# Reordering VectorE's step in the 16-head attentions of a four-layer chain, and more products without use on TensorE

### What is the reference?

```python
# x: (32, 128, 128) float32; ctx_1024: (32, 77, 128); four layers in a row, each an attention and a feed-forward
x = x + tanh(g_xattn[0]) * L0_xattn(layernorm(x), ctx)
x = x + tanh(g_ffn[0])   * L0_ffn(layernorm(x))
x = x + tanh(g_xattn[1]) * L1_xattn(layernorm(x), ctx, ctx)        # 16 heads of 8, biases
x = x + tanh(g_ffn[1])   * L1_ffn(layernorm(x))                    # 8 experts, top 2
x = x + tanh(g_xattn[2]) * L2_xattn(layernorm(x), ctx, mask)       # 4 heads, one key/value head, rope
x = x + tanh(g_ffn[2])   * L2_ffn(layernorm(x))                    # 8 experts, top 2
x = x + tanh(g_xattn[3]) * L3_xattn(layernorm(x), ctx, ctx, pos)   # 16 heads of 8, rope on the queries
x = x + tanh(g_ffn[3])   * L3_ffn(layernorm(x))                    # 8 experts that choose their tokens

def sixteen_heads(xn, ctx):                                        # per tile of 128 rows of x, 77 keys
    q, k, v = xn @ Wq.T + bq, ctx @ Wk.T + bk, ctx @ Wv.T + bv     # L3: q = rope(q)
    return softmax(q @ k.T / sqrt(8)) @ v @ Wo.T + bo              # in each of 16 heads
```

### What does the change do?

In `many_heads` VectorE adds the output projection to x right behind the reciprocal, ahead of the division and of the first maxima; if a tile is being scored in the step, the add also waits for its first half of scores. The first and second merge of the expert results, the placing of the next indices and the moments move behind the first maxima, the last of them behind the second maxima. TensorE gets five products of 512 columns without use in each first step of the pipelines, and in `few_heads` three products of 384 columns per step instead of two.

```diff
@@ many_heads, TensorE
                 r = rope and at(Q_ROW)
+                if k and not d:
+                    keep_busy(pe, g, pST[:, G - 1, :], 5)
                 if d:
@@ many_heads, VectorE (behind the reciprocal)
-                if n:
-                    dve.wait_ge(y_in[n.v], n.round * (16 * CHOICES) + 16 * CHOICES)
-                    takes(n, 0)
+                if o:
+                    dve.wait_ge(projected, o.n + 1)
+                    dve.wait_ge(biased, o.n + 1)
+                    if c:
+                        dve.wait_ge(scored, c.n * G + HALF)
+                    dve.scalar_tensor_tensor(tile_of(g.x, o.n), pS[:, 0, OUT], gate, tile_of(g.x, o.n), ALU.mult,
+                                             ALU.add).then_inc(added, 1)
                 if f:
                     dve.wait_ge(divided, f.n * 2 + 1)
                     dve.tensor_tensor(oT[:, f.two, :], pO[:, O], over[:, :], ALU.mult).then_inc(divided, 1)
                 if c:
                     dve.wait_ge(scored, c.n * G + HALF)
-                    if o:
-                        dve.wait_ge(projected, o.n + 1)
                     dve.wait_ge(max_turned, cnt(c.n - 1))
                     largest(c, 0)
                 if n:
-                    dve.wait_ge(merged, n.n * MERGES + 1)
-                    takes(n, 1)
-                if p:
-                    ...
-                if n:
-                    dve.wait_ge(merged, n.n * MERGES + 2)
+                    dve.wait_ge(y_in[n.v], n.round * (16 * CHOICES) + 16 * CHOICES)
+                    takes(n, 0)
                 if r:
                     ...
+                if n:
+                    dve.wait_ge(merged, n.n * MERGES + 1)
+                    takes(n, 1)
+                    dve.wait_ge(merged, n.n * MERGES + 2)
+                if p:
+                    ...
                 elif n:
                     carry()
                 if n:
                     dve.bn_stats(bn6[:, n.v, :], x_n).then_inc(merged, 1)
                     dve.wait_ge(merged, n.n * MERGES + 3)
-                if n and not o:
-                    carry()
-                if o:
-                    dve.wait_ge(projected, o.n + 1)
-                    dve.wait_ge(biased, o.n + 1)
-                    dve.scalar_tensor_tensor(tile_of(g.x, o.n), pS[:, 0, OUT], gate, tile_of(g.x, o.n), ALU.mult,
-                                             ALU.add).then_inc(added, 1)
-                if n:
-                    dve.bn_aggr(mv[:, n.v, :], bn6[:, n.v, :]).then_inc(merged, 1)
-                if n:
-                    dve.wait_ge(merged, n.n * MERGES + 4)
-                    dve.wait_ge(scaled, cnt(n.n - 3) * SCALES)
-                    dve.tensor_tensor(moments[:, n.v, :], mv[:, n.v, :], signs[:, :], ALU.mult).then_inc(merged, 1)
                 if o:
                     dve.wait_ge(added, o.n + 1)
                 if c:
                     dve.wait_ge(scored, c.n * G + G)
                     largest(c, 1)
-                elif o:
+                elif o or n:
                     carry()
+                if n:
+                    dve.bn_aggr(mv[:, n.v, :], bn6[:, n.v, :]).then_inc(merged, 1)
                 if o:
                     dve.bn_stats(tile_of(g.bn6, o.n), tile_of(g.x, o.n))
+                if n:
+                    dve.wait_ge(merged, n.n * MERGES + 4)
+                    dve.wait_ge(scaled, cnt(n.n - 3) * SCALES)
+                    dve.tensor_tensor(moments[:, n.v, :], mv[:, n.v, :], signs[:, :], ALU.mult).then_inc(merged, 1)
@@ few_heads, TensorE, score
-                for h in range(2):
+                for h in range(3):
                     keep_busy(pe, g, pS[:, h, :], 1, 384)
@@ few_heads, TensorE, step
+                if k and not c:
+                    keep_busy(pe, g, pS[:, 3, :], 5)
```

More of the change, by code:

```diff
@@ L1030, in step @@
                 if n:
-                    dve.wait_ge(merged, n.n * MERGES + 1)
-                    takes(n, 1)
-                if p:
-                    dve.wait_ge(merged, cnt(p.n - 3) * MERGES)
-                    dve.tensor_scalar(where[:, p.v, :], tile_of(g.slots2, p.n), 1.0, None, ALU.mult
-                                      ).then_inc(placed, 1)
-                if n:
-                    dve.wait_ge(merged, n.n * MERGES + 2)
+                    dve.wait_ge(y_in[n.v], n.round * (16 * CHOICES) + 16 * CHOICES)
+                    takes(n, 0)
                 if r:
@@ L1046, in step @@
                                           [P, 2, H, W]), ALU.mult).then_inc(turns, 1)
+                if n:
[3 more added lines that the diff above has]
+                if p:
+                    dve.wait_ge(merged, cnt(p.n - 3) * MERGES)
+                    dve.tensor_scalar(where[:, p.v, :], tile_of(g.slots2, p.n), 1.0, None, ALU.mult
+                                      ).then_inc(placed, 1)
                 elif n:
```

### Where does the old version spend its time?

How to read it: one execution, slowest core, us unless ns; L and a number is a source line. 1 busy time by engine, 2 the same in 40 slices (tenths; PEclk the granted TensorE clock), 3 DMA queues, 4 the chain that set the end, 5 groups by cost and what they waited for, 6 DMA issues and landing times. The chain is left out here.

```text
span 1529.2 us, 39416 instructions
## 1 busy us (share of the span) xinstructions
PE 1174.6 (77%) x13146; PEld 952.1 (62%) x13146; DVE 913.0 (60%) x2773; ACT 676.9 (44%) x1868; POOL 672.8 (44%) x1010
## 2 busy tenths in 40 slices
PE   3777969999845994999982899938998889653664
PEld 2556937777534994788861799935666666442332
DVE  4664646666674444676748799946555565477221
ACT  4764525554346441443525677723333333144221
POOL 1774432232126662755303644258655543000686
PEclk8997969999976997887975899967878899765898
DMA  4004000000013983211110666511000000230232
GB/s 125 16 10 151 1 9 9 7 7 5 2 56 121 279 269 88 52 42 38 29 56 0 191 192 187 160 38 32 20 20 22 18 12 4 105 90 5 39 45 32
DMA packets 105987, 98.75 MB, mean 65 GB/s; under 512 B 35404, under 2 KB 81292, under 8 KB 105068
## 3 DMA queue, kind: packets, MB, share of 16 engines
q1 hardware_dynamic: 91564, 74.78, 16.7%
q0 software_dynamic: 14272, 22.04, 6.9%
HBM read 75.58 MB, written 19.92 MB: 62 GB/s over the span
## 5 line engine op out<-in xcount | busy, mean ns | idle before, releaser
L833 PE MATMUL a_pS<-a_kS,a_qT 32*128 32x308 f32 x512 | 107.7, 496 | 46.0 <-DVE g_x L1057 42.3
L989 DVE TENSOR_REDUCE a_nmax<-a_pS 128x8 f32<-128x616 f32 x128 | 102.0, 797 | 67.1 <-PE a_pS L833 67.1
L954 ACT ACTIVATE a_exT<-a_pST 77x2048 f32<-77x2048 f32 x64 | 119.9, 1874 | 31.3 <-PE a_pST L859 31.3
L932 ACT ACTIVATE a_kT<-a_pF,g_b_l 128x77 f32<-128x77 f32 x64 | 20.9, 326 | 250.3 <-PE a_pF L850 236.4
L814 POOL TENSOR_TENSOR a_kS<-a_kT,a_quad 128x308 f32<-128x308 f32 x64 | 44.8, 700 | 133.1 <-ACT a_xT L940 125.9
L2115 POOL DMA_INDIRECT m2e_xg<-rows,m_index x71 | 67.6, 952 | 71.6 <-PE m2e_pX L2156 64.9
L833 PEld LDWEIGHTS a_pS<-a_kS,a_qT 32*128 32x128 f32 x512 | 42.7, 197 | 70.2 <-issue 36.9
L859 PE MATMUL a_pST<-a_qM,a_kS 32*77 32x128 f32 x2048 | 85.5, 283 | 1.1 <-DVE a_qM L1009 1.1
L2115 POOL DMA_INDIRECT m1e_xg<-rows,m_index x71 | 67.3, 947 | 33.2 <-PE m1e_pX L2156 24.6
L2164 PE MATMUL m1e_pU<-m1e_xT,m1e_w_up 128*128 128x128 f32 x568 | 78.4, 283 | 1.9 <-DVE m1e_hT L2238 1.9
L2164 PE MATMUL m2e_pU<-m2e_xT,m2e_w_up 128*128 128x128 f32 x568 | 76.6, 279 | 0.7 <-issue 0.7
(11 more groups left out here) (518 smaller groups left out, 3542.0 us busy)
## 6 DMA issues: line engine op xcount, KB each, us to landing
m2e_w_up<-in_up SPq DMA_DIRECT2D x71, 258.0 KB
m1e_w_up<-in_up SPq DMA_DIRECT2D x71, 256.0 KB
results<-m1e_y SPq DMA_DIRECT2D x71, 64.0 KB
results<-m2e_y SPq DMA_DIRECT2D x71, 64.0 KB
a_ctxT<-in_ctxT SPq DMA_DIRECT2D x96, 38.5 KB, 1.7
g_x<-in_x SPq DMA_DIRECT2D x2, 1024.0 KB, 6.7
g_down_swiglu<-in_down SPq DMA_DIRECT2D x2, 1024.0 KB, 7.8
g_down<-in_down SPq DMA_DIRECT2D x1, 2048.0 KB, 10.5
```

Source lines behind the costliest of these rows:

```text
L833: pe.matmul(pS[:, i, 0:J * S], group(qT, r)[:, c.v, :], group(kS, r)[:, c.v, :, :].rearrange("p j s -> p (j s)"), start=True, stop=True).t ...
L954: act.activation(exT[:, d.two, :].rearrange("s (q x) -> s q x", q=G), pST[0:S, :, :], ACT.Exp, scale=float(W) ** -0.5).then_inc(exped, 1)
L989: return dve.tensor_reduce(to, pS[:, :, 0:J * S].rearrange("p q (i j s) -> p q i j s", s=S, j=SIDE), AX.X, ALU.max, negate=True).then_inc( ...
```

### How fast was the old version?

| what | value |
| --- | --- |
| time, median of 3 runs | 1530.68 us (1524.78 to 1541.61) |
| profiled execution's own time, its span | 1531.03 us, 1529.2 us |
| busy: TensorE, VectorE, ScalarE, GpSimd | 1174.6, 913.0, 676.9, 672.8 us |
| granted TensorE clock, mean | 0.851 of full speed |
| layer 1 attention, by the scoring products of L833 | about 215 to 410 us |
| layer 2 attention, by the scoring products of L1185 | about 610 to 775 us |
| layer 3 attention, by the scoring products of L833 | about 1035 to 1315 us |

### What did the forecast say?

Layer 3's steps were taken as bounded by VectorE, whose late add kept TensorE idle for 1.57 us. Terms -44 (layer 3) + 5 (layer 1) - 7 (layer 2) - 2 (first steps) = -48 gave 1483 us, range 1458 to 1511.

### Faster or slower?

Faster: a run takes 3.9% less time than it did.

The changed kernel takes 1471.65 us (median of 4 runs, 1469.29 to 1473.62) where the kernel before took 1529.38 us beside it: a ratio of 0.961, 95% interval 0.9552 to 0.9668. The profiled execution spans 1467.5 us, 61.7 us less than the 1529.2 us of before, at a mean granted clock of 0.88 in place of 0.851.

A forecast was written before the change was run, and what follows sets the result against it.

The forecast's parts named there:

- The mechanism in layer 3: Layer 3: add ahead of maxima starts second scores 1.4 us earlier, moved merges fall under TensorE's weighing, clock stays up.
- 22 x 2.0 = 44 us: Layer 3: some 22 steps with an add, a scoring and a merge each get 2.0 us shorter, 44 us less.
- the 7.2: Layer 3: expected step length of about 7.2 us, where the mean before is 9.2, with TensorE idle a few tenths.
- Layer 1, forecast at 5 us slower: Layer 1: add now waits for first scores, second scores start about 0.2 us later in 28 steps, 5 us more.
- the first steps, forecast at 2 us less: First steps of the pipelines: the products added there were put at 2 us less.
- Layer 2, forecast at 7 us less: Layer 2: third product, mostly under an idle wait, should lift the clock from 0.79; about 7 us less.
- The way to be slower: Layer 1: idle 0.41 to 0.6 us drops clock, 36 us more; layer 3 gains less; about 1546 us; over 1% slower 0.05.

### Why was the prediction right, and which terms were off?

The main cause of the gain is the add of the output projection in layer 3's attention. Before, VectorE did it behind the first maxima, the second merge, the rotation and the statistics, and in 20 of 22 steps TensorE idled for 0.8 to 1.6 us until it might write the second half of scores; in the other two it ran so slowly, at the low clock, that it came late for the add. With VectorE's order changed and nothing else, layer 3's attention fell from 308.7 to 252.5 us, all of the 56.2 us that the whole change gained there; with only the add moved, and the products without use added, it fell to 258.5 us. With these products and the old order the kernel took 1529.5 us beside the 1530.1 of before.

- **The mechanism in layer 3 was forecast rightly:** the add's wait goes, the merges hide beside TensorE's second scores and its weighing, and the granted clock between 1110 and 1140 us goes from 0.78 to 1.00. Clock and wait can be told apart over the 22 steps that begin with VectorE's first reciprocal of the stage: 198.3 us before; 176.3 us with the wait kept and TensorE kept busy in it; 153.8 us with the add moved and the first merge still ahead of the maxima; 147.9 us with the whole change. So, taken off in this order, 22.0 us were the clock, 22.5 us the add's wait, 5.9 us the merges.
- **Its size was too small:** 22 x 2.0 = 44 us were forecast, for the 22 steps with an add, a scoring and a merge, from 9.2 us to about 7.2. These, which begin and end one step later than the 22 above, went from 9.15 to 6.72 us in the mean, 53.4 us in all. The term that was mis-sized is the 7.2: the forecast left TensorE idle for a few tenths of a us in each step, but after the change it was busy for 149.43 of 150 us, and its own work in a step takes 6.7 us at full clock. Another 1.5 us came from the eight steps behind them (46.9 us before, 45.4 after), which the sum had not counted, and 1.2 us lie ahead of the first reciprocal. No new wait arises in layer 3, since there the first scores are done before VectorE comes to the add (at 1122.03 and 1122.51 us in one step).
- **Layer 1, forecast at 5 us slower for a new wait on the first scores, was 7.0 us slower.** The wait is the forecast one: TensorE's idle time ahead of the second half went from 0.41 to 0.61 us, and the new order alone made layer 1 4.5 us slower (212.7 us beside 208.2). With the division put ahead of the add its steps were 6.0 us again instead of 6.2, since the division then fills VectorE's 0.35 us of waiting. The Trainium skill, "PSUM — Partial Sum Buffer", section "PSUM bank collisions raise a hardware error", says that two engines on the same bank and the same 32 partitions collide even at different columns; by it neither wait between the add and the scores of its bank can be dropped. Every run here kept these waits, so no run shows a collision.
- **The term that failed is the first steps, forecast at 2 us less.** In layer 1 three groups of products without use (2.31, 1.78 and 1.24 us) stand ahead of the first transposes. The first scores came 1.55 us later for them, the clock fell again behind them, and the first reciprocal came 2.5 us later, which is the rest of layer 1's 7.0 us. Without these products, and with all else of the change, the kernel took 1470.0 us beside 1471.7 with them, so they were worth nothing to the total.
- **Layer 2, forecast at 7 us less, was 9.7 us less between the two profiled executions.** That is a single pair of executions: over the traces with two products per step its attention took 185.1, 181.8 and 182.9 us, over those with three 175.4, 179.3, 180.6, 180.8 and 177.3 us, 4.6 us less in the mean (183.3 and 178.7).
- **The way to be slower did not happen.** The forecast of it had layer 1's clock fall with an idle time of 0.6 us in each step, and 1546 us. The idle time came, 0.6 to 0.7 us in steps of 6.2 us, and the clock stayed at 1.00 in every window between 240 and 420 us.

One thing stays open. The new order alone, with two products in layer 2, had a median of 1487.5 us, 42.6 us less than before, where the whole change brought 57.7; with three products it had 1470.0 us, 17 us apart. Yet in the profiled execution of the former, at 1472.3 us its quickest, layer 2 took 181.8 us, only some 3 us above the mean with three. The other executions of the former had mean clocks of 0.857 to 0.867 against the 0.875 of that one, but no trace shows in which stage. With the old order the products of the change brought nothing measurable (1529.5 us beside the 1530.1 of before).

### What carries over to other kernels?

Where one engine alternates with another over the same banks, look for the last thing that the waiting engine waits for and do it first; move everything that only later steps need behind the release, and then ask whether the moved operation itself has to wait for something now, as in layer 1. When TensorE's clock is below full in a steady stage, price a wait twice: by its length and by what the steps would take at full clock, which a run with the wait filled by products without use shows directly. Products in front of real work can delay it (here the first scores of layer 1 by 1.55 us), so put them only where TensorE would wait anyway.

### What did the runs show of the hardware?

In layer 3 before, with idle times of at most 1.6 us in steps of 8.0 to 10.9 us, the granted clock was 0.85 over 180 us, and TensorE moved between its levels of 1.2 and 2.4 GHz within the stage: the same four score products took 1.40 us at 1084.74 us and 0.79 us at 1093.64. With at most 0.35 us in the steps of the filled wait, with next to none in the steps of 6.7 us and with 0.6 to 0.7 us in layer 1's steps of 6.2 us it was 1.00. The Trainium skill, "TensorE: Matmul & The Clock Gate", section "HAM oscillation — how this bites in real kernels", tells of a kernel whose clock falls again in every pass over a wait; the trace of before agrees in kind, with 0.85, but not in every pass: steps at full clock (7.99 us, at 1.00) alternate with steps of up to 10.88 us, and its waits are short semaphore waits between engines, where the page's are DMA waits.

A stage at full clock at its start did not keep it: before, the clock was 1.00 from 1060 to 1074 us and 0.78 from 1074 to 1084. Products in the first steps did not change that: with five in each of them and the old order, layer 3's clock rose to 0.94 (1026 to 1036 us), was back at 0.50 from 1036 to 1046 us and at 1.00 when the 22 steps began, as without them, and these took 199.3 us beside 198.3 us without the products.
